# Neighbour scores and their maximum worked out ahead of the score maxima in a two-layer decoder

## The diff under test

The products, the sum over channels and the maximum of the two neighbour scores move from behind the twelfth reduction to behind `shifted(1)`, ahead of the first. Their maximum, already scaled by -1/16, is kept in a new tile `peak`; after the twelfth reduction one instruction scales `smax` and takes the minimum with `peak`. The two places to yield now stand behind the write of `nm`.

```diff
+        peak = sb("peak", [P, QT, NH])
...
                     token(1)
                     dve.wait_ge(sa_tok[1].sem, sa_tok[1].at(b, 4))
                     shifted(1)
+                    dve.wait_ge(sa_v[1].sem, sa_v[1].at(b, 4))
+                    tt(prod[:, :, 0, :], tok[:, :, 0, :], tok[:, :, 1, :], ALU.mult)
+                    step(tt(prod[:, :, 1, :], tok[:, :, 0, :], tok1[:, :, 0, :], ALU.mult))
+                    settle()
+                    step(red(near[:], prod[:].rearrange("p t a (h c) -> p (t a h) c", c=HD), AX.X, ALU.add))
+                    settle()
+                    step(tt(near[:, :, 1, :], near[:, :, 1, :], first, ALU.add))
+                    settle()
+                    step(tt(peak[:], near[:, :, 0, :], near[:, :, 1, :], ALU.max))
+                    settle()
+                    step(ts(peak[:], peak[:], -1.0 / SHIFT_UNIT, None, ALU.mult))
                     yield
                 yield
                 for g in range(12):
...
                 else:
-                    dve.wait_ge(sa_v[1].sem, sa_v[1].at(b, 4))
-                    tt(prod[:, :, 0, :], tok[:, :, 0, :], tok[:, :, 1, :], ALU.mult)
-                    step(tt(prod[:, :, 1, :], tok[:, :, 0, :], tok1[:, :, 0, :], ALU.mult))
                     settle()
-                    yield
-                    step(red(near[:], prod[:].rearrange("p t a (h c) -> p (t a h) c", c=HD), AX.X, ALU.add))
-                    settle()
-                    step(tt(near[:, :, 1, :], near[:, :, 1, :], first, ALU.add))
-                    step(tt(smax[:], smax[:], near[:, :, 0, :], ALU.max))
-                    settle()
-                    step(tt(smax[:], smax[:], near[:, :, 1, :], ALU.max))
-                    settle()
-                    yield
-                    ts(nm, smax[:], -1.0 / SHIFT_UNIT, None, ALU.mult).then_inc(sa_nm[1].sem, 1)
+                    stt(nm, smax[:], -1.0 / SHIFT_UNIT, peak[:], ALU.mult, ALU.min).then_inc(sa_nm[1].sem, 1)
+                    yield
+                    yield
                     dve.wait_ge(sa_nm[1].sem, sa_nm[1].at(b, 1))
                     for j in range(2):
                         m = stt(near[:, :, j, :], nm, SHIFT_UNIT, near[:, :, j, :], ALU.mult, ALU.add)
```

## What the kernel has to compute

```python
def _L1_attn_ref(x, W_q, b_q, W_k, b_k, W_v, b_v, W_o, b_o, rel_k_table, rel_v_table):
    ...
    scale = jnp.sqrt(jnp.asarray(D, x.dtype))
    ...
    scores = jnp.einsum('bhqd,bhkd->bhqk', Qh, Kh)
    idx = _rel_index(S, S)
    rel_k = rel_k_table[idx]
    scores = (scores + jnp.einsum('bhqd,qkd->bhqk', Qh, rel_k)) / scale
    causal = jnp.tril(jnp.ones((S, S), dtype=bool))
    scores = jnp.where(causal[None, None], scores, jnp.asarray(-1000000000.0, scores.dtype))
    attn = jax.nn.softmax(scores, axis=-1)
    out = jnp.einsum('bhqk,bhkd->bhqd', attn, Vh)
    rel_v = rel_v_table[idx]
    out = out + jnp.einsum('bhqk,qkd->bhqd', attn, rel_v)
    out = out.transpose(0, 2, 1, 3).reshape(B, S, E)
    return out @ W_o + b_o
```

## Baseline

| | |
|---|---|
| time, median of 3 runs | 2072.41 us (2070.93 to 2074.59) |
| span of the profiled execution | 2068.3 us |
| PE busy | 1809.4 us (87%), 19768 matmuls |
| PE weight loads | 1388.0 us (67%) |
| DVE busy | 1192.5 us (58%) |
| POOL (GpSimd) busy | 1012.5 us (49%) |
| ACT (ScalarE) busy | 904.1 us (44%) |
| score maxima on DVE (line 1739), both layers | 123.8 us in 192 reductions |
| 616 to 626 us (score maxima of one layer-1 self attention) | PE busy 8.71 of 10.00 us, DVE 8.24; granted PE clock 0.83 |
| 626 to 630 us (neighbour scores) | PE busy 1.40 of 4.00 us, DVE 3.71; granted PE clock 0.92 |
| 630 to 650 us (second pass of scores, values) | PE busy 19.01 of 20.00 us, POOL 16.23; granted PE clock 0.85 |

### Its profile

The page is one execution under the profiler, slowest core; times in us unless marked ns, Lnnn a source line. Parts: engine busy times, 40 slices in busy tenths (PEclk is TensorE's granted clock), DMA queues, the critical chain, the costliest instruction groups (busy, mean ns, idle before and its releaser), DMA issues.

```text
span 2068.3 us, 50292 instructions
## 1 busy us (share of the span) xinstructions
PE 1809.4 (87%) x19768; PEld 1388.0 (67%) x19768; DVE 1192.5 (58%) x3121; ACT 904.1 (44%) x1883; POOL 1012.5 (49%) x1088
## 2 busy tenths in 40 slices
PE   5677879899899989889898998989989888989997
PEld 2443567667676677666776676866767667767885
DVE  5354466654775557744675546755567545664553
ACT  2522344444444444445444454444544444444443
POOL 2402454556435563356635474455633566346664
PEclk6575699988999998998999998999989999899998
DMA  6100000001000010000100010000100000000000
GB/s 181 27 1 1 4 25 1 2 2 28 4 2 2 4 28 2 2 3 4 28 1 2 2 28 4 2 3 2 28 4 1 2 2 4 2 1 2 2 4 3
DMA packets 24141, 23.26 MB, mean 11 GB/s; under 512 B 16266, under 2 KB 22132, under 8 KB 23412
## 3 DMA queue, kind: packets, MB, share of 16 engines
q1 hardware_dynamic: 23892, 19.89, 3.5%
HBM read 18.83 MB, written 1.05 MB: 10 GB/s over the span
## 4 chain that ended last, share of the span: by engine, by line
PE 50%; POOL 16%; issue 16%; DVE 13%; ACT 4%; POOLq 0%; SPq 0%; DVEq 0%; DMA 0%; ACTq 0%
POOL xp_l L1458 9%; POOL pr_l L1458 5%; PE ps L945 4%; PE ps L947 4%; PE ps L946 4%; PE ps L912 3%; PE ps L1123 3%; PE ps L963 3%; PE ps L964 3%; PE ps L965 3%; DVE xmax_x L1817 2%; DVE smax L1739 2%; PE ps L985 1%; PE ps L1108 1%; PE ps L1110 1%
## 5 line engine op out<-in xcount | busy, mean ns | idle before, releaser
L1458 POOL TENSOR_TENSOR xp_l<-xp 128x512 f16<-128x512 f32 (+1 forms) x672 | 665.4, 991 | 827.3 <-ACT xp L1306 825.4
L1306 ACT ACTIVATE xp<-ps 128x512 f32<-128x512 f32 (+1 forms) x672 | 381.1, 567 | 574.4 <-PE ps L947 490.1
L1817 DVE TENSOR_REDUCE xmax_x<-ps 128x1 f32<-128x512 f32 x576 | 392.2, 687 | 298.4 <-PE ps L912 289.1
L1458 POOL TENSOR_TENSOR pr_l<-pr 128x512 f16<-128x512 f32 (+1 forms) x248 | 250.0, 1032 | 114.8 <-ACT pr L1258 111.5
L963 PE MATMUL ps<-c_tok,xp 128*128 128x97 f16 (+1 forms) x1248 | 201.0, 214 | 5.9 <-ACT oq L1316 5.4
L963 PE MATMUL ps<-cx_tok,xp 128*128 128x97 f16 (+1 forms) x1248 | 197.2, 211 | 6.7 <-ACT oq L1316 6.1
L965 PE MATMUL ps<-c_tok,xp_l 128*128 128x97 f16 (+1 forms) x1248 | 200.4, 213 | 0.0
L964 PE MATMUL ps<-c_tok,xp 128*128 128x97 f16 (+1 forms) x1248 | 200.3, 213 | 0.0
L964 PE MATMUL ps<-cx_tok,xp 128*128 128x97 f16 (+1 forms) x1248 | 196.5, 211 | 0.0
L965 PE MATMUL ps<-cx_tok,xp_l 128*128 128x97 f16 (+1 forms) x1248 | 196.4, 210 | 0.0
L945 PE MATMUL ps<-xq_h,c_hl 99*128 99x256 f16 (+1 forms) x624 | 180.3, 289 | 0.0
(11 more groups left out here) (365 smaller groups left out, 4453.5 us busy)
## 6 DMA issues: line engine op xcount, KB each, us to landing
ct<-in_ctxT SPq DMA_DIRECT2D x8, 600.4 KB
raw_tok<-in_ctx SPq DMA_DIRECT2D x8, 576.0 KB
c_wg<-in_wg SPq DMA_DIRECT2D x1, 1088.0 KB, 7.6
c_wu<-in_wu SPq DMA_DIRECT2D x1, 1088.0 KB, 9.7
c_wd<-in_wd SPq DMA_DIRECT2D x1, 1088.0 KB, 4.9
xin<-in_x SPq DMA_DIRECT2D x8, 128.0 KB, 2.1
out<-ys SPq DMA_DIRECT2D x8, 128.0 KB, 1.8
c_wd<-in_sel SPq DMA_DIRECT2D x1, 768.0 KB
```

The lines of the kernel that those rows point to most:

```text
L1306: fn(xp_slot(i, n)[0:k_, 0:w], bank(first_bank + n % 2, k_, 0, w), ACT.Exp, scale=scale).then_inc(xa_e[i].sem, 1)
L1458: sub = lambda out, a, b_: nc.gpsimd.tensor_tensor(out, a, b_, ALU.subtract)
L1817: red(cross.xmax[:, t, c:c + 1], bank(PART_BANK[q], P, 0, PARTS[c][1]), AX.X, ALU.max).then_inc(xa_xd[1].sem, 1)
```

## A guess before measuring

PE was taken to bound the kernel. Per self attention 2.9 less 1.8 us gains 1.1 us, eight make 9 us, taken as 7 us because part of the wait may return: 2065.5 us, range 2057 to 2075 us.

## Timing with the edit

Slower: a run takes 0.59% more time than it did.

The change makes the kernel slower: 2090.23 us median (2080.90 to 2092.56, 5 runs) against 2074.59 us (2070.93 to 2076.27, 5 runs) for the kernel before in the same session, ratio 1.0059 with a 95% interval of 1.0033 to 1.0086. (The ratios in this text are not quotients of two medians; here that would be 1.0075.) The profiled execution (span 2079.1 us) is the fastest of the five, so its trace shows less than the median loss.

The account below looks back on a forecast made before the run.

Parts of the forecast that it names:

- the wait for nm that the change removes: Ahead of PE's transposes of nm: 23.3 us in 8 self attentions, 2.9 us each, nearly all expected to go.
- the delay that the early neighbour work brings: Ahead of the first reduction: 2.3 us of work, 0.57 us hidden by DVE idling, 1.8 us passed on to PE.
- the clock as a constant: Per self attention, waits of 2.9 less 1.8 us gave a 1.1 us gain, with no clock term in the sum.
- the strongest way to the other side: Maxima stage: all 2.3 us passed on, lower clock costs 1.5 us more each; 2080 us; chance of slower 0.13.

## Afterwards

### Why the prediction was wrong

**The main cause.** The change is slower (2090.23 against 2074.59 us, ratio 1.0059) because PE's granted clock fell, not because PE waits more. Take as the maxima stage the stretch from the first matmul of the score maxima to PE's transposes of nm (the scaled negative maxima), in the layer-1 self attentions two to eight. The neighbour work, done ahead of the first reduction, makes PE stand 2.3 us there (0.5 us before) in six of the seven, and the clock is at half for 3 to 10 us behind that stand. The half clock in the seven stages rose from 7 to 48 us. With the stand filled by 20 matmuls that nothing reads, and DVE's order left alone, it was 3 us, and the kernel took 2069.05 us, ratio 0.9988 (0.9959 to 1.0017). With the neighbour work done early and also left in its old place, the time was 2110.56 us, ratio 1.0202.

**Right: the wait for nm that the change removes.** I forecast that nearly all of PE's 23.3 us ahead of the transposes would go; 20.7 us went. With the neighbour work left out altogether, so that only this side of the change is left, the kernel took 2059.62 us, ratio 0.9912, some 14 us less than before (2073.23 us in that session).

**Right: the delay that the early neighbour work brings.** I forecast 2.3 us of work ahead of the first reduction, the first reduction 1.8 us later and the whole 1.8 us passed on to PE. The work took 2.35 us, the reduction came 1.8 us later, and PE's stand ahead of the fourth group grew from 0.46 to 2.28 us. Over the kernel PE's wait for the reductions grew by 12.0 us, against 8 times 1.8, which is 14.4.

**Missed, small: a new wait behind nm.** I left nothing over for the step after the transposes. Once nm came early, PE reached the second pass before DVE had done the other work that follows nm (a stream reduction, two `near` updates, the residual), and waited 6.0 us for `slots` in place of 1.4 us. With it, the three waits (nm, reductions, `slots`) fell by 4.1 us, not 9.

**Wrong, and it turned the sign: the clock as a constant.** The sum was made of waits at a fixed clock: "the sum for one self attention is 2.9 less 1.8, a gain of 1.1 us". PE's idle time over the kernel did fall, by 2.8 us; the clock took 15.5 us. I had the mechanism as the strongest way to the other side, at 2080 us, with 1.5 us of lost clock for each self attention in the maxima stage; slower as a whole had a chance of 0.13. Measured in the profiled execution, the half clock in that stage rose by 41 us over seven, about 2.9 us of lost time each (a microsecond at half clock loses half a microsecond of matmul time). In the second pass, from the transposes of nm to the output projection, it rose by nearly as much (30 to 68 us), which nothing in the forecast had; the rest of the kernel held some 48 us less. A row that spoke for a higher chance was already there: a stage at 0.83 of full with stands of only half a microsecond each. It was no rule, as the same stands left five of the seven stages at 1.00.

**The clock of the second pass is not settled.** In four kernels PE does not stand for nm: the kernel after, the one with the neighbour work left out, the one with the early stand filled, and the kernel before with its wait for nm filled by 24 matmuls that nothing reads. Their second passes held 68, 75, 65 and 78 us of half clock against 30 us before, and the last took 2089.91 us, ratio 1.0102. In 19 of their 28 second passes a stretch of 10 to 20 us at half began 1.5 to 2.8 us behind a stand of 0.69 us for ACT. The kernel before has that stand too, and none of its seven passes had such a stretch. That speaks for the removed wait for nm as the cause. But with the neighbour work done early as well and the wait kept, two of seven passes had one (17 us each), and all seven together held 70 us. What exactly lowers the clock there stays open. It is not what makes the change a loss: with the neighbour work left out, the second pass lost as much and the kernel was still faster than before.

The Trainium skill, page "TensorE: Matmul & The Clock Gate", section "What's actually happening", describes a clock of two states, in which idleness brings the lower one and activity lifts it. By that rule, the maxima stage agrees: half clock behind a stand of 2.3 us, full clock with the stand filled. The second pass does not: with the stand filled, PE was busy 25.43 of 26.80 us there and still had a granted clock of 0.81, and in the kernel after PE was busy for all of 10.20 us at half; the measurement decides.

### What to carry to other kernels

Work moved out of a wait on an engine that feeds TensorE must be priced where it lands by two numbers, the wait and the granted clock of the stretch behind it; equal idle time in a new place is not equal time. Check a changed kernel by PE's idle time (span less busy time) and (1 - mean granted clock) times the span, before any chain of waits: here the first said faster by 2.8 us and the second slower by 15.5 us. To tell a wait from its effect on the clock, fill the stand with matmuls that nothing reads and leave the order alone. Read the clock of the stages behind as well: the same filling of another stand, the wait for nm in the kernel before, cost 1.0%.

### What the runs showed of the hardware

- In the maxima stage a stand of PE of 2.3 to 2.6 us was followed by half clock within 1.5 us of its end, 3 to 10 us long, in twelve of twelve self attentions (the third to the eighth, in the kernel after and in the one with the neighbour work done both early and late). With the stand filled, it was followed by none in six of six; one had 3.4 us later in the stage. In the second self attention of the kernel after PE stood 1.6 us, ending about a microsecond earlier in the stage, and no half clock followed (stage at 1.00); with the neighbour work done both early and late, half clock began 5.6 us behind the same stand.
- Full clock did not come back with the next matmuls: at half, PE was busy 9.29 of 10.20 us behind the early stand, and 10.20 of 10.20 us in the second pass.
- Taking a stand away can go with a lower clock: 2.6 us of waiting replaced by matmuls made the kernel before 1.0% slower. Three of its seven second passes were at 0.66, PE busy 29.20 of 30.10 us, where they had been at 0.87 and 0.93; the other four were at 0.80 to 1.00.
